# Embedding gathers in runs of two behind each other's landing, and two more groups looked up by products

## What was changed

`HOT_COUNT` gives for each chunk how many of the four hot groups are looked up by products: it goes from 2 to 4 in the last chunk, so groups 2 and 3 of that chunk are no longer gathered (24 gathered groups in place of 26, 384 gathers in place of 416). Ahead of every second gather GpSimd waits until the gather just before it has landed in its slot, and the wait for the planned products, which stood ahead of every gather, now stands there too. In the chunk before the last, the layer steps of an output tile are no longer taken in twos but, as in the chunk before that one, in longer batches, which makes room for the look-ups of the two groups.

```diff
-HOT_COUNT = (4, 4, 4, 2)
+HOT_COUNT = (4, 4, 4, 4)
...
-            starts = list(range(0, len(tile) - 1, 2)) if t > 1 else [0, 4] if at < 2 else [0]
+            starts = list(range(0, len(tile) - 1, 2)) if HOT_COUNT[t + 1] < HOT_GROUPS else [0, 4] if at < 2 else [0]
...
-PARTS_AT = list(range(GATHERS))
+PARTS_AT = list(range(0, GATHERS, 2))
...
+def landed(k, m):
+
+    i = k * GATHERS + m - 1
+    return i // GATHERS % ROW_SLOTS, 16 * (i // GATHERS // ROW_SLOTS * GATHERS + i % GATHERS + 1)
...
                 for m in range(GATHERS):
                     if m in PARTS_AT:
-
+                        if k + m > 0:
+                            slot, count = landed(k, m)
+                            pool.wait_ge(rows_gathered[slot], count)
                         if GATHERS_DUE[k * GATHERS + m] < 0:
                             wait(pool, hot_used, units_due(k, m))
                         else:
```

## What the kernel has to compute

```python
e = jnp.stack([tbl_0[ids[:, 0]], ..., tbl_39[ids[:, 39]]], axis=1)       # [2048, 40, 32]
_I_IDX, _J_IDX = np.triu_indices(40, k=1)
z = jnp.einsum('bke,kef,bkf->bk', e[:, _I_IDX, :], W, e[:, _J_IDX, :])   # [2048, 780]
h = jnp.concatenate([z, dense_ctx], axis=1)
h = jnp.maximum(h @ W_top1 + b_top1, 0.0)                                # 512
h = jnp.maximum(h @ W_top2 + b_top2, 0.0)                                # 256
y = h @ W_top3                                                           # 1
```

## The kernel as it stood

| | |
|---|---|
| time, median of 3 runs | 657.51 us (656.24 to 657.86) |
| the profiled execution: time, span | 657.18 us, 655.4 us |
| TensorE busy | 635.4 us (97%) |
| VectorE busy | 535.5 us (82%) |
| GpSimd busy | 403.9 us (62%) |
| ScalarE busy | 241.5 us (37%) |
| granted TensorE clock, mean | 0.999 of full speed |
| chain that ended last | PE 96%, ACT 1%, DVE 1%, DMA 1%, issue 1% |

### Its profile

The page is one execution under the profiler, slowest core; times in us unless marked ns, Lnnn a source line. Parts: engine busy times, 40 slices in busy tenths (PEclk is TensorE's granted clock), DMA queues, the critical chain, the costliest instruction groups (busy, mean ns, idle before and its releaser), DMA issues.

```text
span 655.4 us, 11435 instructions
## 1 busy us (share of the span) xinstructions
PE 635.4 (97%) x4928; PEld 198.2 (30%) x4928; DVE 535.5 (82%) x513; ACT 241.5 (37%) x181; POOL 403.9 (62%) x423
## 2 busy tenths in 40 slices
PE   3889999999999999999999999999999999999998
PEld 1333222332323233333323323232222223222233
DVE  6999999999789896969689989877888888888800
ACT  3657688776345445555125355000000000000002
POOL 5777767776766676676667666666666766550000
PEclk9999999999999999999999999999999999999999
DMA  8923303033213021102220202002211202001000
GB/s 287 351 83 94 95 13 94 13 84 82 55 41 93 12 66 40 45 14 64 57 62 14 60 12 63 13 13 61 60 34 40 62 13 60 12 11 49 1 0 1
DMA packets 26963, 38.08 MB, mean 58 GB/s; under 512 B 9552, under 2 KB 16352, under 8 KB 26784
## 3 DMA queue, kind: packets, MB, share of 16 engines
q1 hardware_dynamic: 13568, 30.49, 14.3%
q0 software_dynamic: 13312, 6.84, 6.9%
q10 hardware_dynamic: 32, 0.01, 0.0%
HBM read 22.36 MB, written 0.01 MB: 34 GB/s over the span
## 4 chain that ended last, share of the span: by engine, by line
PE 96%; ACT 1%; DVE 1%; DMA 1%; issue 1%; DVEq 0%; SPq 0%
PE tps L729 34%; PE zps L751 29%; PE mlp_ps L802 16%; PE mlp_ps L782 11%; PE tps L802 4%; DMA zs<-in_hot_table 1%; DVE prods L707 1%; ACT eT L579 0%; PE zps L738 0%; ACT parts L553 0%; ACT eT L572 0%; PE mlp_ps L807 0%; DVE hot L650 0%; DVE zs L642 0%; DVEq L329 0%
## 5 line engine op out<-in xcount | busy, mean ns | idle before, releaser
L707 DVE TENSOR_TENSOR prods<-tps,eT 128x1024 f32<-128x1024 f32 x400 | 468.3, 1216 | 81.9 <-PE tps L729 79.2
L514 POOL DMA_INDIRECT rows<-in_table,idx x416 | 403.2, 969 | 182.4 <-DVE prods L707 90.6
L729 PE MATMUL tps<-eT,weights 32*128 32x512 f32 x1600 | 238.2, 640 | 2.2 <-ACT eT L579 2.2
L751 PE MATMUL zps<-prods,select 128*32 128x512 f32 x1600 | 202.7, 601 | 1.4 <-DVE prods L707 0.5
L729 PEld LDWEIGHTS tps<-eT,weights 32*128 32x128 f32 x1600 | 69.9, 183 | 127.4 <-DVE prods L707 82.6
L782 PE MATMUL mlp_ps<-hot,parts 128*32 128x512 bf16 x1344 | 93.9, 389 | 13.5 <-DVE hot L650 10.4
L561 ACT ACTIVATE hot<-ids,minus_code 128x2048 bf16<-128x2048 int16 x47 | 93.8, 1995 | 27.1 <-PE mlp_ps L782 26.8
L564 ACT ACTIVATE hot<-hot,ones 128x2048 bf16<-128x2048 bf16 x47 | 94.1, 2002 | 1.5
L802 PE MATMUL mlp_ps<-zs,w1s 128*128 128x512 f32 x182 | 88.3, 613 | 0.0
L751 PEld LDWEIGHTS zps<-prods,select 128*32 128x32 f32 x1600 | 36.8, 108 | 148.0 <-DVE prods L707 82.9
L530 ACT ACTIVATE zs<-zps 128x512 f32<-128x512 f32 x28 | 16.7, 597 | 135.2 <-PE zps L751 135.2
(11 more groups left out here) (29 smaller groups left out, 49.2 us busy)
## 6 DMA issues: line engine op xcount, KB each, us to landing
eT<-eT SPq DMA_DIRECT2D x38, 192.0 KB
ids<-in_hot_ids SPq DMA_DIRECT2D x14, 512.0 KB, 4.1
rows<-in_table,idx POOLq DMA_INDIRECT x416
eT<-eT SPq DMA_DIRECT2D x38, 128.0 KB
eT<-eT SPq DMA_DIRECT2D x38, 64.0 KB
zs<-in_hot_table SPq DMA_DIRECT2D x4, 512.0 KB, 9.1
w1s<-in_w SPq DMA_DIRECT2D x1, 1792.0 KB
weights<-in_wt SPq DMA_DIRECT2D x1, 960.0 KB, 9.4
```

The costliest lines, as they stand in the source:

```text
L514: pool.indirect_dma_start(rows[:, k % ROW_SLOTS, m * EMB:(m + 1) * EMB], None, table, bass.IndirectOffsetOnAxis(ap=idx[:, g, t, m:m + 1], ...
L707: dve.tensor_tensor(prods[:, at % PROD_SLOTS, 2 * half:2 * half + 2, :], tps[:, (2 * at + half) % PAIR_BANKS, :, :], tiles, ALU.mult).then ...
L729: last = pe.matmul(tps[:, (2 * at + half) % PAIR_BANKS, bank, :], weights[part, n, :], eT[part, slot_of(t, g), :], start=True, stop=True)
L751: last = pe.matmul(zps[EMB * r:EMB * (r + 1), :], select[:, off:off + EMB], prods[:, at % PROD_SLOTS, bank, :], start=kt < KT - 1 and slot ...
```

## Measured

New time over old: 1.338, so slower.

| | before | after |
|---|---|---|
| time, median of 8 runs each | 657.08 us (656.24 to 657.86) | 878.9 us (877.14 to 882.03) |
| ratio, 95% interval | | 1.338 (1.336 to 1.341), slower |
| span of the profiled execution | 655.4 us | 878.0 us |
| granted TensorE clock, mean | 0.999 | 0.885 |

The account below looks back on a forecast made before the run. GpSimd, waiting for landings, was to be the limit: 192 pairs of 3.45 us are 662 us, from 4.5 us on to about 667 us, plus 62 us of tail and 2 us over the span give 731 us, between 695 and 770.

Parts of the forecast that it names:

- GpSimd becomes the limit: Whole kernel: GpSimd's waits for landings set the pace in place of TensorE, which was busy in 97% of the span before.
- from late in the first: TensorE's waits for gathered groups were to come in every chunk, starting late in the first chunk.
- The frame of the sum: Whole span: gathers from 4.5 us, 192 pairs taking 662 us, last landing at about 667 us, then 62 us of tail.
- A pair of 3.45 us: GpSimd's gathers: 3.15 us until a pair has landed plus 0.3 us to the next start; 192 pairs, 662 us.
- 1.9 us until that one lands: One gather, start to landing: about 1.9 us, read from when the DMA windows show its bytes moving.
- 0.3 us until the next pair starts: GpSimd after a landing: an estimated 0.3 us, the gap it leaves between gathers before the change.
- 13.4 us of products for the added look-ups: TensorE: 192 more small bfloat16 products, 13.4 us, mostly disappearing in its waits for gathered groups.
- The other side: Rival: landing seen sooner, a pair under 3.0 us, TensorE stays the limit, about 657 us; no chance of its own given.
- about 670 us for a pair near 3.1 us: Side case of the rival: with a pair near 3.1 us the kernel takes about 670 us, still slower.

## Review

### Why the prediction had the direction and the limit right, and the time too low

The prediction was 731 us, between 695 and 770; the kernel took 878.9. Slower was right, and so was the reason: GpSimd's wait for landings makes it the limit in TensorE's place. The size of one term, the time of a pair of gathers, was wrong.

**The main cause.** GpSimd may issue the next two gathers only when the gather just in front has landed, so each of 192 pairs carries a landing that nothing hides. Shown by taking that wait alone out of the changed kernel: 667.8 us in place of 878.9, so 211 us of the 222 us lost are its doing. With the wait moved one run back, still 190 waits but one run always under way, it took 669.4 us. With runs of four, 96 landings in place of 192, it took 740.3 us.

**GpSimd becomes the limit: right.** TensorE fell from 97% to 80% of the span and waited 152.3 us, in 18 places, for transposes whose gathers had not landed. It did so in every chunk, as predicted, though not only from late in the first: the first such wait ends at 84.7 us, at the second gathered group. The frame of the sum (first gather, pairs, tail) held too: 4.42 us to the first gather, 191 steps from pair to pair of 4.22 us on average, 3.6 us from the start of the last pair to its landing, and 63.8 us of tail make 878.0, the span.

**A pair of 3.45 us: the step that failed.** The prediction made it of 1.25 us from the first gather to the second, 1.9 us until that one lands and 0.3 us until the next pair starts. It measured 4.22 us; 0.77 us on 192 pairs is 148 us, the whole miss. It has two parts.

First, the landing. The prediction took it as 1.9 us, the end of the bytes in the DMA's windows. The median from a gather's start to its landing was 2.4 us. The windows of 0.2 us behind the last gather of the kernel after (start 811.80) show the difference; the last columns are granted clock, DMA share and GB/s, and DVE is the third engine:

```profile
813.20:813.40 0.20, 0.00 (x0) 0.00 (x0) 0.00 (x0) 0.00 (x0) 0.00 (x0) 0.90 0.00 0
813.40:813.60 0.20, 0.00 (x0) 0.00 (x0) 0.00 (x0) 0.00 (x0) 0.00 (x0) 0.50 0.42 67
813.60:813.80 0.20, 0.00 (x0) 0.00 (x0) 0.00 (x0) 0.00 (x0) 0.00 (x0) 0.50 0.11 16
813.80:814.00 0.20, 0.00 (x0) 0.00 (x0) 0.00 (x0) 0.00 (x0) 0.00 (x0) 0.50 0.00 0
814.00:814.20 0.20, 0.00 (x0) 0.00 (x0) 0.04 (x1) 0.00 (x0) 0.00 (x0) 0.50 0.00 0
```

The bytes are through by 813.8 at the latest, 2.0 us after the start: the reading of the bytes was good. The transpose that waits for them starts only at 814.16:

```profile
814.16 0.71 DVE L665 STREAM_TRANSPOSE eT<-rows 128x512 f32<-128x512 f32 x1 [6.08 <-DMA rows<-in_table,idx]
```

So some 0.4 us pass between the last byte and the engine that waits for it, and the DMA's windows can't show them. With 2.4 us to the landing and 0.23 us (not 0.3) to the next start, a pair is 1.25 + 2.4 + 0.23 = 3.88 us, the 3.9 us of the quiet stretches; against 3.45 that is 83 us in 192 pairs.

The Trainium skill (DMA: Bandwidth & Descriptors, section "Anatomy of one DMA — SWDGE (gpsimd) path") says that the semaphore of a DMA is updated only once the write of the last byte is confirmed, and that a trace shows when the bytes start. The 0.4 us agree with that. It puts most of the fixed 2 us into this confirmation; here the trace differs, with about 1.6 us from the gather's start to the first bytes (0.95 us of it GpSimd's own instruction) and 0.4 us behind the last.

Second, the prediction had no term for disturbances, that is for pairs that take longer than a quiet one. They add 0.34 us per pair on average, 65 us in 191 steps. About 15 us of it lie in the first five pairs, while tables and weights are loaded: they take 34.9 us (4.42 to 39.34) where five quiet ones take 19.4. The landing of a gather in the first 40 us:

```profile
DMA to landing us min/median/max: 2.4/5.8/7.2
```

Another 15 us lie where a new group begins (23 starts, a step of 4.55 us on average against 3.88). Most of that is on GpSimd and not in the landing, which took 2.46 us there on average: GpSimd starts 0.75 to 0.85 us behind it, elsewhere 0.26. Here the last gather of a group starts at 780.03, the transpose that its landing releases at 782.52, and the next group's first gather only at 783.34:

```profile
780.03 0.94 POOL L522 DMA_INDIRECT rows<-in_table,idx  x1 [0.30 <-issue]
782.52 0.71 DVE L665 STREAM_TRANSPOSE eT<-rows 128x512 f32<-128x512 f32 x1 [9.24 <-DMA rows<-in_table,idx]
783.34 0.95 POOL L522 DMA_INDIRECT rows<-in_table,idx  x1 [2.37 <-DVE eT L665]
```

The gap is the same 0.85 us at 251.33 and 652.96, where no transpose stands beside it, so the transpose is not its cause.

The rest is scattered and is mostly slow landings: 38 of the other 186 took over 2.6 us. The largest of these stands beside other transfers: SyncE issues a load of ids at 234.02 and six copies from 234.47, and the gathers issued before hold GpSimd until 239.09.

```profile
233.77 0.94 POOL L522 DMA_INDIRECT rows<-in_table,idx  x1 [0.30 <-issue]
239.09 0.94 POOL L522 DMA_INDIRECT rows<-in_table,idx  x1 [4.38 <-DMA rows<-in_table,idx]
```

That those transfers caused it is argued from the order in time; no run took them away. Nor does a run say what fills GpSimd's longer gap at a group's start. With runs of four, half as many landings, the disturbances were 60 us in all; so most of them do not go with the number of landings.

**13.4 us of products for the added look-ups, which vanish in the waits: right.** The sum above reaches the span without a term for them. With the wait for the landing taken out they do not vanish: the small products went from 93.9 to 107.6 us on TensorE, the longer layer batches gave 2.2 us back, TensorE was busy 646.9 us in place of 635.4, and the kernel took 10 us more than before. The 32 gathers and two transposes fewer gained nothing that shows: before the change TensorE waited for no gathered group.

**The other side, a landing seen sooner than the windows say: it went the opposite way.** In the rows above the landing is seen some 0.4 us after the last bytes of the windows, not before. The figure that the prediction gave beside it, about 670 us for a pair near 3.1 us, does not come out of its own sum: 4.5 + 192 x 3.1 + 62 + 2 is 664 us.

### What to carry to other kernels

A wait for the landing of the run in front turns a stream of transfers into a chain: each run costs its issue plus the whole latency, times the number of runs. Before such a wait goes in, multiply that out and hold it against when the last transfer is needed; here 192 x 3.88 us is 745 us where some 590 us were there. If transfers have to be held back, wait for the run before the one in front: with two semaphores for each slot, taken in turn, that cost next to nothing here (669.4 us against 667.8 without any wait).

For the latency, take the time until the waiting engine moves, not the end of the bytes (2.4 us here, not 1.9), and leave room for pairs that take longer than a quiet one: the mean was 4.22 us against 3.88.

### What the runs showed of the hardware that was not expected

TensorE's granted clock fell while it waited for gathers: in the windows of 0.2 us above it goes from 0.90 to 0.50 of full speed (1.2 GHz in place of 2.4) as TensorE stands idle before the last transpose. It was back at 1.00 by 821 us, with TensorE busy since 814.93. The mean over the span was 0.885, against 0.999 before and 1.0 without the wait. The eight products behind the last transpose took 3.19 us at the low clock; the same eight took 1.96 us before the change, at 1.00:

```profile
814.93 3.19 PE L737 MATMUL tps<-eT,weights 32*128 32x512 f32 x8 [5.77 <-DVE eT L665]
```

```profile
594.56 1.96 PE L729 MATMUL tps<-eT,weights 32*128 32x512 f32 x8
```

Over the span TensorE was busy 706.2 us with the products that took 646.9 us without the wait. It cost little here, since GpSimd set the pace: the tail behind the last transpose, where TensorE sets it again, took 63.8 us, against 61.9 us before and without the wait (667.7 - 605.8).
